# Six output buffers for the ternary weights, VectorE signs one slot, an earlier norm and a turn by TensorE in gate stage 0, two down-matrix halves kept

### What is the reference?

```python
b, l, d = hidden_states.shape                        # called on _layernorm(x)
q = jax.nn.silu(_causal_dwconv(hidden_states @ W_q, conv_w_q))   # k, v alike
beta = jax.nn.sigmoid(hidden_states @ W_b)
delta_out, _ = _delta_rule_chunkwise(...)            # chunks of 32, state 256x256 a head
fir_s = _causal_dwconv(vc, fir_short_w...)           # 3 taps
fir_l = _causal_dwconv(vc, fir_long_w...)            # 31 taps
gate_in = jnp.concatenate([hidden_states, fir_s, fir_l, delta_out], -1)
hid = jax.nn.gelu(gate_in @ W_fuse1 + b_fuse1, approximate=False)   # 4096 -> 2048
logits = (hid @ W_fuse2 + b_fuse2).reshape(b, l, H, 4)
o = p_ctx[..., 0:1] * fir_s + p_ctx[..., 1:2] * fir_l + p_ctx[..., 2:3] * delta_out + p_val[..., None] * v
return _rmsnorm(o, norm_w).reshape(b, l, H * DV) @ W_o

def _weight_quant(w):                                # w_gate, w_up, w_down: 4M values each
    scale = 1.0 / jnp.clip(jnp.mean(jnp.abs(w)), 1e-05)
    return jnp.clip(jnp.round(w * scale), -1.0, 1.0) / scale
def _act_quant(x):
    scale = 127.0 / jnp.clip(jnp.max(jnp.abs(x), axis=-1, keepdims=True), 1e-05)
    return jnp.clip(jnp.round(x * scale), -128.0, 127.0) / scale
def _L0_ffn_ref(x, ...):
    return _bitlinear(silu(_bitlinear(x, w_gate)) * _bitlinear(x, w_up), w_down)

x = x + _L0_attn_ref(_layernorm(x), ...)             # x: 16 x 2048 x 1024 f32
x = x + _L0_ffn_ref(_layernorm(x), ...)
```

### What does the change do?

- Six buffers `qo` where there were four; the last slot of the up matrix is clamped to -1 and 1 by VectorE in two passes and written as fp8 by it.
- The first three loads of the down-matrix sum are issued in the prologue; the order of the up units and of the sums on ScalarE and VectorE is changed a little.
- Halves 12 and 15 of the down matrix stay in the buffers of the sum and are quantised from there; 14 are read again.
- In gate stage 0, GpSimd's power for the norm stands ahead of ring load 4 instead of 9, ScalarE normalises before block 2 instead of 3, and the normalised input is turned by TensorE after blocks 13 and 14 (two sets of eight 128x128 blocks each time) and copied out by VectorE, instead of four DMA transposes.
- Not shown: two places that waited for the last four stores of the prologue wait for the last six.

```diff
--- before.py
+++ after.py
@@ -91,7 +91,7 @@
     **{f"full{b}": (1, 1) for b in BANKS}, **{f"free{b}": (1, 1) for b in BANKS},
 
     "const": (1, 16), "constg": (2, 16), "pre_pe": (1, 1), "pre_dve": (1, 1), "pre_act": (1, 1), "pre_dma": (1, 1),
-    "cast": (2, 16), "back": (6, 16), "wq_in": (8, 16), "wq_out": (4, 16), "wq_absA": (1, 1), "wq_mag": (1, 1), "wq_q": (1, 1),
+    "cast": (2, 16), "back": (6, 16), "wq_in": (8, 16), "wq_out": (6, 16), "wq_d": (1, 1), "wq_absA": (1, 1), "wq_mag": (1, 1), "wq_q": (1, 1),
     "ds_in": (4, 16), "ds_v": (1, 1), "ds_a": (1, 1), "ds_sum": (1, 1), "ds_sc": (1, 1), "onesd": (1, 16),
     "dq_in": (4, 16), "dq_mag": (1, 1), "dq_q": (1, 1), "dq_out": (4, 16),
     "rtau_e": (1, 1), "nw_b": (1, 1), "wq_sum": (1, 1), "wq_sc1": (1, 1),
@@ -200,7 +200,7 @@
 
     wsl = [at(f"wsl{i}", 8 + 16 * i, 4096, F32) for i in range(8)]
     h_tok0 = at("h_tok0", 88, 4096)
-    qo = [at(f"qo{i}", 136 + 4 * i, 4096, F8) for i in range(4)]
+    qo = [at(f"qo{i}", k0, 4096, F8) for i, k0 in enumerate((136, 140, 144, 148, 160, 164))]
     dsb = [at(f"dsb{i}", k0, 2048, F32) for i, k0 in enumerate((8, 72, 80, rb + 24))]
     dqb = [at(f"dqb{i}", k0, 2048, F32) for i, k0 in enumerate((24, 32, rb + 16, rb + 24))]
     dqo = [at(f"dqo{i}", 16 + 2 * i, 2048, F8) for i in range(4)]
@@ -279,7 +279,7 @@
 
 
     WORD = (0, 1, 2, 3, 6, 7, 4, 5)
-    units = [(wi, key, u) for wi, key in enumerate("gu") for u in ((5, 6, 0, 1, 2, 3, 4, 7) if wi == 1 else WORD)]
+    units = [(wi, key, u) for wi, key in enumerate("gu") for u in ((5, 6, 0, 4, 1, 2, 3, 7) if wi == 1 else WORD)]
     EARLY = (4, 7, 10, 13, 15, 6, 9, 12)
     TAIL = 3
     casts = ([("f1", u) for u in EARLY] + [("f1", u) for u in range(16) if u not in EARLY]
@@ -295,6 +295,7 @@
         if i >= 2:
             w.wait_ge(*s["cast"].at(i - 2))
         e.dma_start(slot(s_w[key], u), slot(w_hbm[key], u)).then_inc(*s["cast"].mark(i, slot=i % 2))
+    NQ = len(qo)
     N_CONST = len(CONSTS) + 11
     DG = [("h", n) for n in range(2)] + [("c", n) for n in range(3)] + [("s", n) for n in range(2)]
 
@@ -356,25 +357,33 @@
             w.wait_ge(*s["full" + XY[c]].at("h", 0, c))
         load_w(e, 0, WORD[7])
         for g, (wi, key, u) in enumerate(units):
-            w.wait_ge(*s["wq_q"].at(g))
-            e.dma_start(slot(s_w[key], u), qo[g % 4][:, :]).then_inc(*s["wq_out"].mark(g, slot=g % 4))
+            w.wait_ge(*s["wq_q"].at(g) if g < 15 else s["wq_d"].at())
+            e.dma_start(slot(s_w[key], u), qo[g % NQ][:, :]).then_inc(*s["wq_out"].mark(g, slot=g % NQ))
+            if (wi, u) == (1, 0):
+                sp_d_sum(e, w, 0)
+            if (wi, u) == (1, 4):
+                sp_d_sum(e, w, 1)
+                sp_d_sum(e, w, 2)
 
     def act_pre(e, w):
         w.wait_ge(s["const"].sems[0], 16 * N_CONST)
         e.activation(lt[0:1, 4:8], lt[0:1, 0:4], AF.Exp, bias=0.0, scale=-1.0).then_inc(*s["rtau_e"].mark())
         act_ln(e, w, 0)
         for wi in range(2):
+            if wi:
+                for g in (4, 5):
+                    w.wait_ge(*s["wq_out"].at(g))
             for u in WORD[0::2]:
                 w.wait_ge(*s["wq_in"].at(wi, u))
                 e.drain()
                 e.activation(ajunk[:, :], wsl[u][:, :], AF.Abs, bias=0.0, scale=1.0,
                              accum_out=wqa[:, wi * 8 + u:wi * 8 + u + 1])
             e.drain().then_inc(*s["wq_absA"].mark(wi))
-            for g in range(8 * wi, 8 * wi + 8):
+            for g in range(8 * wi, 8 * wi + 8 - wi):
                 w.wait_ge(*s["wq_mag"].at(g))
-                if g >= 4:
-                    w.wait_ge(*s["wq_out"].at(g - 4))
-                e.activation(qo[g % 4][:, :], wsl[units[g][2]][:, :], AF.Sign, bias=epsb[:, 3:4], scale=1.0,
+                if g >= NQ:
+                    w.wait_ge(*s["wq_out"].at(g - NQ))
+                e.activation(qo[g % NQ][:, :], wsl[units[g][2]][:, :], AF.Sign, bias=epsb[:, 3:4], scale=1.0,
                              saturate=False).then_inc(*s["wq_q"].mark(g))
 
                 if wi < 1 and g > 8 * wi:
@@ -464,6 +473,11 @@
                 wt = wsl[units[g][2]]
                 e.tensor_scalar(wt[:, :], wt[:, :], ffsc[:, 2 * wi:2 * wi + 1], MAGIC, ALU.mult, ALU.add
                                 ).then_inc(*s["wq_mag"].mark(g))
+        e.drain()
+        e.tensor_scalar(wt[:, :], wt[:, :], MAGIC, 1.0, ALU.subtract, ALU.min)
+        e.drain()
+        w.wait_ge(*s["wq_out"].at(15 - NQ))
+        e.tensor_scalar(qo[15 % NQ][:, :], wt[:, :], -1.0, None, ALU.max, saturate=False).then_inc(*s["wq_d"].mark())
 
     def dve_dg(e, w, g):
         kind, n = DG[g]
@@ -487,9 +501,8 @@
         i.then_inc(*s["cdg"].mark(g))
 
     NH = 16
-    H1_AT = 7
-    DS_ACT = {9: 6, 16: 8, 23: 10, 30: 12, 37: 14}
-    DS_DVE = {12: 7, 19: 9, 26: 11, 33: 13, 39: 15}
+    DS_ACT = {9: 6, 16: 8, 23: 10, 33: 13, 36: 14}
+    DS_DVE = {12: 7, 19: 9, 26: 11, 30: 12, 39: 15}
 
     def sp_back(e, w, i):
         key, u = BACK[i]
@@ -503,15 +516,18 @@
         e.dma_start(onesd[:, 128:129], onesf_c[:, :]).then_inc(*s["onesd"].mark(1))
         for i in range(3):
             sp_back(e, w, i)
-        for h in range(NH):
+        for h in range(3, NH):
             if h in (4, 5, 6):
                 sp_back(e, w, h - 1)
-            if h >= 4:
-                w.wait_ge(*s["ds_a" if h - 4 in DS_ACT.values() else "ds_v"].at(h - 4))
-            e.dma_start(dsb[h % 4][:, :], slot(w_hbm["d"], h // 2, 2048, h % 2 * 2048)
-                        ).then_inc(*s["ds_in"].mark(h, slot=h % 4))
-        for h in range(NH - 4, NH):
+            sp_d_sum(e, w, h)
+        for h in (NH - 3, NH - 2):
             w.wait_ge(*s["ds_a" if h in DS_ACT.values() else "ds_v"].at(h))
+
+    def sp_d_sum(e, w, h):
+        if h >= 4:
+            w.wait_ge(*s["ds_a" if h - 4 in DS_ACT.values() else "ds_v"].at(h - 4))
+        e.dma_start(dsb[h % 4][:, :], slot(w_hbm["d"], h // 2, 2048, h % 2 * 2048)
+                    ).then_inc(*s["ds_in"].mark(h, slot=h % 4))
 
     def dve_d_sum(e, w, h):
         w.wait_ge(*s["ds_in"].at(h))
@@ -553,33 +569,46 @@
         e.tensor_copy(ffsc[:, 4:6], ps["D1"][:, 0:2]).then_inc(*s["freeD1"].mark())
         e.drain()
 
+    KEPT = (12, 15)
+
+    def d_half(i):
+        return KEPT[i] if i < 2 else (i - 2 if i < 14 else i - 1)
+
+    def d_buf(i):
+        return dsb[KEPT[i] % 4] if i < 2 else dqb[(i - 2) % 4]
+
+    def sp_d_in(e, w, i):
+        h = d_half(i)
+        e.dma_start(dqb[(i - 2) % 4][:, :], slot(w_hbm["d"], h // 2, 2048, h % 2 * 2048)
+                    ).then_inc(*s["dq_in"].mark(i, slot=(i - 2) % 4))
+
     def sp_d_quant(e, w):
 
         w.wait_ge(*s["dv"].at(0, "end"))
         w.wait_ge(*s["da"].at(0, "end"))
         w.wait_ge(*s["fl"].at(0, NC - 1))
-        for h in range(NH + 4):
-            if h == H1_AT:
-                sp_h(e, w, 1)
-            if h >= 4:
-                w.wait_ge(*s["dq_q"].at(h - 4))
-                e.dma_start(slot(s_w["d"], (h - 4) // 2, 2048, h % 2 * 2048), dqo[h % 4][:, :]
-                            ).then_inc(*s["dq_out"].mark(h - 4, slot=h % 4))
-            if h < NH:
-                e.dma_start(dqb[h % 4][:, :], slot(w_hbm["d"], h // 2, 2048, h % 2 * 2048)
-                            ).then_inc(*s["dq_in"].mark(h, slot=h % 4))
-
-    def dve_d_mag(e, w, h):
-        w.wait_ge(*s["dq_in"].at(h))
-        e.tensor_scalar(dqb[h % 4][:, :], dqb[h % 4][:, :], ffsc[:, 4:5], MAGIC, ALU.mult, ALU.add
-                        ).then_inc(*s["dq_mag"].mark(h))
-
-    def act_d_sign(e, w, h):
-        w.wait_ge(*s["dq_mag"].at(h))
-        if h >= 4:
-            w.wait_ge(*s["dq_out"].at(h - 4))
-        e.activation(dqo[h % 4][:, :], dqb[h % 4][:, :], AF.Sign, bias=epsb[:, 3:4], scale=1.0,
-                     saturate=False).then_inc(*s["dq_q"].mark(h))
+        for i in (2, 3, 4):
+            sp_d_in(e, w, i)
+        for i in range(NH):
+            h = d_half(i)
+            w.wait_ge(*s["dq_q"].at(i))
+            e.dma_start(slot(s_w["d"], h // 2, 2048, h % 2 * 2048), dqo[i % 4][:, :]
+                        ).then_inc(*s["dq_out"].mark(i, slot=i % 4))
+            if 1 <= i < NH - 4:
+                sp_d_in(e, w, i + 4)
+
+    def dve_d_mag(e, w, i):
+        if i >= 2:
+            w.wait_ge(*s["dq_in"].at(i))
+        e.tensor_scalar(d_buf(i)[:, :], d_buf(i)[:, :], ffsc[:, 4:5], MAGIC, ALU.mult, ALU.add
+                        ).then_inc(*s["dq_mag"].mark(i))
+
+    def act_d_sign(e, w, i):
+        w.wait_ge(*s["dq_mag"].at(i))
+        if i >= 4:
+            w.wait_ge(*s["dq_out"].at(i - 4))
+        e.activation(dqo[i % 4][:, :], d_buf(i)[:, :], AF.Sign, bias=epsb[:, 3:4], scale=1.0,
+                     saturate=False).then_inc(*s["dq_q"].mark(i))
 
     def pre_done(e, w, me):
 
@@ -642,7 +671,7 @@
             return
         if (key, u) in POW_AT:
             pool_o(e, w, it, POW_AT[key, u])
-        if (key, u) == ("f1", 9):
```

(27 more changed lines are left out.)

### Where does the old version spend its time?

The page is one execution under the profiler, slowest core; times in us unless marked ns, Lnnn a source line. Parts: engine busy times, 40 slices in busy tenths (PEclk is TensorE's granted clock), DMA queues, the critical chain, the costliest instruction groups (busy, mean ns, idle before and its releaser), DMA issues.

```text
span 3860.7 us, 63248 instructions; the slowest of 8 cores (3845.5 to 3860.7 us)
## 1 busy us (share of the span) xinstructions
PE 3420.4 (89%) x21175; PEld 1719.7 (45%) x21175; DVE 1787.4 (46%) x3780; ACT 1610.8 (42%) x2865; POOL 368.1 (10%) x559
## 2 busy tenths in 40 slices
PE   1056798999999999999999999999999999999799
PEld 0023444554445444544445444544445444544344
DVE  5525416661365406661366406661366407651343
ACT  3445436451364316451364316441464317541222
POOL 0100002000110002000110002000110002000100
PEclk9988899999999999999999999999999999999899
DMA  7898995845541565245531565145531565145224
GB/s 239 238 236 160 220 283 123 164 101 185 165 114 50 128 218 138 63 92 182 166 113 50 137 209 143 58 99 180 161 113 50 142 211 142 53 105 180 77 68 108
DMA packets 306016, 546.99 MB, mean 142 GB/s; under 512 B 224489, under 2 KB 224651, under 8 KB 273642
## 3 DMA queue, kind: packets, MB, share of 16 engines
q0 software_dynamic: 62384, 343.25, 31.1%
q1 hardware_dynamic: 242170, 182.92, 18.3%
q10 hardware_dynamic: 1152, 16.78, 1.5%
HBM read 487.12 MB, written 57.93 MB: 141 GB/s over the span
## 4 chain that ended last, share of the span: by engine, by line
PE 65%; DVE 11%; DVEq 6%; DMA 6%; issue 5%; ACT 4%; ACTq 2%; POOL 0%; SPq 0%; POOLq 0%
PE psD L1385 22%; PE psD L1626 14%; PE psD L1814 6%; PE psD L856 5%; PE psX L1830 3%; PE psY L1830 3%; DVE z L1699 2%; PE psD L885 2%; DMA wsl<-w_u 1%; DMA wsl<-w_g 1%; DMA s_wq<-ring 1%; DVEq L1288 1%; PE psX L1139 1%; PE psY L246 1%; DVE S_f L1291 1%
## 5 line engine op out<-in xcount | busy, mean ns | idle before, releaser
L1626 PE MATMUL psD<-ringq,yqf 128*128 128x512 fp8e4 x3984 | 971.7, 380 | 33.5 <-ACT tslc L1677 20.7
L1626 PEld LDWEIGHTS psD<-ringq,yqf 128*128 128x128 bf16 x3984 | 371.7, 98 | 379.8 <-issue 64.4
L1385 PE MATMUL psD<-ff,ring 128*128 128x512 bf16 x2048 | 463.1, 379 | 0.0
L856 PE MATMUL psD<-h,ring 128*128 128x512 bf16 x1536 | 363.1, 387 | 25.1 <-DMA ring<-w_v 21.6
L1397 ACT ACTIVATE hid<-psD,b1b 128x512 bf16<-128x512 f32 x128 | 87.9, 686 | 678.5 <-PE psD L1385 678.4
L1385 PEld LDWEIGHTS psD<-ff,ring 128*128 128x128 bf16 x2048 | 200.5, 98 | 242.1 <-issue 0.8
L1699 DVE SCALAR_TENSOR_TENSOR z<-psD,ystat,tslc 128x512 bf16<-128x512 f32 x256 | 191.8, 749 | 158.3 <-PE psD L1626 92.2
L1677 ACT ACTIVATE tslc<-psD,ystat 128x512 bf16<-128x512 f32 x256 | 175.6, 686 | 188.7 <-PE psD L1626 155.9
L1385 PE MATMUL psD<-h,ring 128*128 128x512 bf16 x1024 | 244.9, 382 | 0.6 <-DVE do_feat L264 0.6
L1385 PE MATMUL psD<-do_feat,ring 128*128 128x512 bf16 x1024 | 241.9, 379 | 0.0
L856 PEld LDWEIGHTS psD<-h,ring 128*128 128x128 bf16 x1536 | 143.0, 99 | 216.9 <-issue 70.4
(11 more groups left out here) (324 smaller groups left out, 5226.1 us busy)
## 6 DMA issues: line engine op xcount, KB each, us to landing
ring<-s_wf POOLq DMA_DIRECT2D x120, 1024.0 KB, 7.1
x<-x SPq DMA_DIRECT2D x16, 2048.0 KB, 12.1
ringq<-s_wg POOLq DMA_DIRECT2D x64, 512.0 KB, 3.7
ringq<-s_wu POOLq DMA_DIRECT2D x64, 512.0 KB, 3.6
ringq<-s_wd POOLq DMA_DIRECT2D x64, 512.0 KB, 4.0
wsl<-w_g SPq DMA_DIRECT2D x8, 2048.0 KB, 31.2
wsl<-w_u ACTq DMA_DIRECT2D x8, 2048.0 KB, 32.0
dsb<-w_d SPq DMA_DIRECT2D x16, 1024.0 KB, 24.4
```

Of the source, the lines that this page charges most:

```text
L856: i = e.matmul(ps[b][:, :], sl[:, k * 512 + (m % 4) * 128:k * 512 + (m % 4) * 128 + 128], h[:, k * 512:(k + 1) * 512], start=(k == 0), sto ...
L1385: i = e.matmul(ps[b][:, :], chunk(sl, k), part(k), start=(k == 0), stop=(k == 31))
L1626: i = e.matmul(ps[b][:, :], yqf[it % 2][:, k * 512 + t2 * 128:k * 512 + t2 * 128 + 128], sl[:, k * 512:(k + 1) * 512], start=(k == 0), sto ...
```

### What were the times without the change?

| | before |
|---|---|
| median of 3 runs | 3869.3 us (3863.37, 3869.3, 4194.83) |
| the profiled execution's own time | 3862.29 us |
| span of its slowest core, of all cores | 3860.7 us, 3845.5 to 3860.7 us |
| busy share: TensorE, VectorE, ScalarE, GpSimd | 89%, 46%, 42%, 10% |
| moved from and to HBM | 487.12 MB read, 57.93 MB written |

### What did the forecast say?

It took ScalarE's signs to bound the prologue, transfers the first projections, late input and logits gate stage 0, and TensorE the steady tiles. Gains 8 + 11 + 8 = 27 us, from 3869 to 3842 us, range 3824 to 3859.

### What happened to the run time?

Change in run time: -0.3%.

The changed kernel took 3852.01 us (median of 8 runs), the kernel before 3869.35 us beside it. Some executions of every kernel here were disturbed on one die: these medians include them, while the ratios and the times given further on leave them out. The ratio is 0.997 (95% interval 0.9959 to 0.9981): about 11.6 us gained, where 27 were forecast.

A forecast was written before the change was run, and what follows sets the result against it.

The forecast's parts named there:

- Prologue, 8 us forecast: End of prologue: six buffers and the eighth sign on VectorE free ScalarE, so TensorE's first matmuls start earlier; 8 us.
- Projections, 11 us forecast: First projections, waiting for transfers: three down-matrix loads gone from there, 3 MB at 255 GB/s, about 12 us; 11 counted.
- Gate stage 0, 8 us forecast: Gate stage 0: 8 + 1 + 4.3 us of waits and slow restart gone, less 5 for the turn; net 8 us.
- TensorE's wait of 8.0 us behind ScalarE's late normalisation: Gate stage 0: the norm's power stood behind ring loads; ending this 8.01 us wait gains 8, its slow restart 1 more.
- the 4.3 of the slowest: End of gate stage 0: TensorE's 4.32 us wait for logits, behind a late down-matrix slice, goes as that slice comes earlier.
- the 5 us forecast: Gate stage 0, cost: TensorE turns four sets at 1.02 us, and about 1 us for the last copy out.
- The case that would have made the kernel slower: Gate stage 0: last slice still some 128 us in, stage about 9 us longer; without transfer gains, kernel about 3878 us.

### Why was the prediction wrong in size?

The main cause of the outcome: from the end of the weight signs to the end of the first projections the kernel is bound by transfers (DMA share 0.95), and the change takes few of their bytes away. From VectorE's last scaling of the prologue to the last projection matmul of tile 0, 26.9 MB were moved before and 25.6 MB after, and the time fell from 110.1 to 104.2 us, by 5.9 us where 19 were forecast. The kernel gains 11.6 us instead of 27, most of it in gate stage 0.

- **Prologue, 8 us forecast: right on the spot, lost behind it.** More buffers and a sign on VectorE were to let TensorE's first matmuls start earlier. TensorE starts 13.6 us after the last scaling instead of 21.8. But the weights it needs next do not come earlier. With the new prologue alone on top of the gate part the kernel stood at 0.9979 of the time before, without it at 0.9977, and scaling to last projection took 109.6 and 109.9 us. The 8.4 us by which TensorE started earlier came back as 8.1 us longer projections, 6.9 of them a longer wait for the q weights. The error was to add a term in front of a transfer-bound stretch to a term inside it.

- **Projections, 11 us forecast: the failed step.** They became 2.3 us longer. The forecast took three down-matrix loads, 3 MB, as gone from the projections and priced them at 255 GB/s, 12 us; they were moved into the prologue's last 20 us, where the DMA engines had little room (share 0.91 on the slowest core before, 0.98 after, from 188 to 212 us). The price of bytes was near: with the three loads left out, scaling to last projection took 95.8 us, against 109.6 with them behind the first stores back of the ring, 13.8 us for 3 MB (about 11 by the ratios, 0.9951 and 0.9979). Moved up, they gave 5.4 by the traces (109.6 to 104.2) and about 3.5 by the ratios (0.9979 to 0.997, with overlapping intervals). The wait changed its name, from the v weights (20.4 us on average) to the q weights (20.2). On average over the cores the up matrix's stores took 19.4 us to land (median of each core's eight) instead of 9.3, and 11.0 with the early loads put back; SyncE issued the first store back of the k weights at 222.2 us instead of 213.8, and GpSimd the first load of q, which waits for it, at 231.1 instead of 222.5. The store back that took 31.49 us did get shorter, to 15.67.

- **Was it the order in the queue?** Issuing the first two stores back ahead of the wait for the prologue's stores won 2.1 us in this stretch, while the unchanged kernel's own two profiles differ by 2.0 (110.1 and 112.1), so order is a small part at most. The Trainium skill says, on the page "DMA: Bandwidth & Descriptors", section "Rules for kernel authors", that DMAs of SyncE, ScalarE and GpSimd run on the same 16 engines and interleave, so that spreading them adds no bandwidth. The trace before agrees that they share them: from 188 to 300 us SyncE's queue took 47.7% and GpSimd's 47.3% of the engines' time, 95% together.

- **Gate stage 0, 8 us forecast: right in size, with two terms off that cancel.** Start of the stage to the logits fell from 129.6 to 121.7 us. TensorE's wait of 8.0 us behind ScalarE's late normalisation went on every core; 3.0 and 0.6 us of waiting for ScalarE on two cores are left, both in the stage's last 30 us. The last down slice was scaled 107.9 us into the stage instead of 124.2, so the logits no longer waited for it; but that wait had been 2.5 us on average over the cores, where the forecast booked the 4.3 of the slowest. The new costs were smaller than the 5 us forecast: 0.61 us for each of four sets turned, and 1.2 us of waiting for the copies out. The forecast had priced a set at 1.02 us, read where the granted clock was 0.52 (the 1.2 GHz level); the sets ran at 1.00 (2.4 GHz). The case that would have made the kernel slower, a last slice still scaled 128 us into the stage so that TensorE waits for the input's copy out, did not come. The gate part alone, with the two halves kept, gave a ratio of 0.9977, about 9 us. The 7.9 us rest on one pair of profiles: this stage took 133.5 us in the second profile of the unchanged kernel, and 123.1 to 125.0 us in the four other kernels with the new gate stage.

- **Missed: +2 us in the delta stretch.** Keeping half 12 unchanged moved its sum from ScalarE, which writes over the buffer, to VectorE, and half 13 the other way. The kernel before with only the places and engines of three sums changed took 151.2 us from the last projection to the gate stage, against 149.2 unchanged on the same chip. In the changed kernel this stretch grew from 149.1 to 151.6. Which of the three new places costs it was not tried.

The forecast stretches add up to 27 us. Measured: 5.9 from prologue and projections, 7.9 from the gate stage, less 2.5 in the delta stretch.

### What carries over to other kernels?

Before a gain is booked for an earlier start, ask what the started work waits for next; here that was a transfer in a stretch with a DMA share of 0.95, and the gain became a longer wait. Price a moved transfer by the room where it lands, and only a removed one by the stretch that it leaves: by the traces 3 MB removed gave 13.8 us, the same 3 MB moved gave 5.4. The time to landing shows it: the eight stores of the up matrix took 20.4 us (median, slowest core) to land where they had taken 9.8.

### What was not expected of the hardware?

The two kinds of load are not alike in price. The queues of the kernel before, 188 to 300 us (packets, MB, share of 16 engines):

```profile
q1 hardware_dynamic: 3338, 18.34, 47.7%
q0 software_dynamic: 1455, 8.38, 47.3%
```

GpSimd's queue carries here the loads that turn f32 weights into bf16. It took as much of the engines' time for 8.38 MB as SyncE's queue for 18.34 MB: over 112 us, 6.3 us for a counted MB against 2.9. By engine time a counted MB of this queue thus cost about twice one of SyncE's; that the change of type is the reason was not tried. The rate (242 GB/s from 212 to 300 us on that core) looked less full than the share (0.97). A second surprise was how little the sum of a transfer-bound stretch moved: 110.1, 109.6 and 109.9 us in three kernels whose parts differed by 8 us, though the unchanged kernel took 112.1 us in its second profile.
